# Causal mask moved from TensorE into VectorE's row maximum, last tile counted in two halves, new order and banks

## The diff under test

The fourth product of every score tile, the bf16 identity and the bf16 mask go. A float32 mask of 1024 columns, zero but for its last block, is built once, and VectorE's row maximum becomes a tensor_tensor_reduce: score (PSUM) plus mask (SBUF), scaled by -1, written to a new SBUF tile, with the running minimum (the negated maximum) beside it. The exponential reads that SBUF tile, with scale -1, so the score's bank is free once VectorE is done. The last tile's five comparisons and its gate run in two halves of 64 columns each, in turns, with a semaphore of their own for the right half; the gate of tile 6 goes from VectorE to GpSimd. The order of steps, the banks and the calls of every engine are new throughout. Cut to its core:

```diff
@@ -85,16 +86,16 @@
 
 
     STEPS = {
-        ('M',): 1, ('MODA',): 1, ('T1', 0): 4, ('GA',): 3, ('QBIAS',): 2, ('BROW',): 6, ('T1', 1): 4, ('MODB',): 5,
-        ('Q', 0): 2, ('GB',): 1, ('V', 0): 0, ('T1', 2): 3, ('V', 1): 6, ('Q', 1): 5, ('T1', 3): 7, ('V', 2): 4,
-        ('S', 1): 3, ('S', 0): 2, ('Q', 2): 1, ('Q', 3): 6, ('S', 2): 4, ('S', 3): 7, ('S', 4): 0, ('S', 5): 2,
-        ('PT', 1, 0): 4, ('PT', 2, 0): 5, ('S', 6): 6, ('S', 7): 0, ('PT', 0, 0): 4, ('PT', 5, 1): 5,
-        ('PT', 3, 0): 2, ('A', 2): 3, ('PT', 5, 0): 7, ('A', 1): 6, ('PT', 4, 0): 5, ('A', 0): 2, ('A', 3): 3,
-        ('PT', 6, 0): 4, ('PT', 7, 1): 2, ('PT', 4, 1): 0, ('PT', 6, 1): 1, ('PT', 7, 0): 7, ('A', 4): 6,
-        ('V', 3): 4, ('T2', 0): 1, ('A', 5): 3, ('T2', 1): 4, ('A', 6): 0, ('FC', 0, 0): 6, ('FC', 0, 1): 2,
-        ('A', 7): 7, ('T2', 2): 6, ('FC', 1, 0): 2, ('FC', 1, 1): 3, ('DN', 0): 4, ('DN', 1): 6, ('T2', 3): 1,
-        ('FC', 2, 0): 5, ('FC', 2, 1): 2, ('DN', 3): 3, ('DN', 2): 7, ('FC', 3, 0): 0, ('FC', 3, 1): 4,
-        ('DN', 4): 1, ('DN', 5): 5, ('DN', 6): 7, ('DN', 7): 2,
+        ('M',): 1, ('MODA',): 5, ('QBIAS',): 6, ('T1', 0): 4, ('GA',): 2, ('T1', 1): 0, ('BROW',): 7, ('MODB',): 3,
+        ('Q', 0): 4, ('V', 0): 6, ('V', 1): 5, ('Q', 1): 2, ('T1', 2): 6, ('S', 1): 4, ('S', 0): 0, ('GB',): 1,
+        ('V', 2): 3, ('T1', 3): 6, ('S', 2): 2, ('Q', 2): 5, ('S', 3): 7, ('Q', 3): 1, ('PT', 1, 0): 0, ('S', 4): 3,
+        ('S', 5): 5, ('PT', 3, 0): 7, ('S', 6): 1, ('PT', 0, 0): 7, ('S', 7): 3, ('A', 1): 6, ('PT', 5, 0): 5,
+        ('V', 3): 1, ('PT', 2, 0): 7, ('A', 3): 0, ('PT', 5, 1): 1, ('A', 0): 7, ('PT', 4, 0): 4, ('PT', 4, 1): 2,
+        ('PT', 6, 0): 0, ('PT', 6, 1): 7, ('A', 2): 3, ('A', 5): 6, ('A', 4): 7, ('PT', 7, 0): 0, ('T2', 0): 2,
+        ('A', 6): 5, ('PT', 7, 1): 6, ('T2', 1): 4, ('FC', 0, 1): 2, ('FC', 0, 0): 7, ('A', 7): 0, ('T2', 2): 6,
+        ('FC', 1, 1): 2, ('FC', 1, 0): 3, ('DN', 1): 0, ('DN', 0): 7, ('T2', 3): 4, ('FC', 2, 1): 5, ('FC', 2, 0): 1,
+        ('DN', 3): 6, ('DN', 2): 4, ('FC', 3, 0): 3, ('FC', 3, 1): 1, ('DN', 4): 0, ('DN', 5): 7, ('DN', 6): 1,
+        ('DN', 7): 3,
     }
...
@@ -115,8 +116,7 @@
             return [sem(f"{name}{i}") for i in range(n)]
 
         ident = sb("ident", [P, P])
-        ident16 = sb("ident16", [P, P], BF16)
-        mask16 = sb("mask16", [P, P], BF16)
+        mask = sb("mask", [P, T])
         warm = nc.const_aps.tensor(1.0, (P, BANK), BF16)
         minus_half = sb("minus_half", [P, 2])
...
@@ -155,6 +155,7 @@
         q_h, q_l = sb("q_h", [P, T], F32R), sb("q_l", [P, T], F32R)
         neg_max, row_sum, row_rec = sb("neg_max", [P, NT]), sb("row_sum", [P, NT]), sb("row_rec", [P, NT])
         values = sb("values", [P, NT, D])
+        logits = [sb(f"logits{t}", [P, (t + 1) * P]) for t in range(NT)]
         probs = [sb(f"probs{t}", [P, (t + 1) * P]) for t in range(NT)]
         probs_t = [sb(f"probs_t{t}", [P, t + 1, P]) for t in range(NT)]
         x1 = sb("x1", [P, NT, D])
...
@@ -399,16 +413,14 @@
                 own = slice(t * P, keys)
                 if t < BLOCKS:
                     n = max(keys, PAIR)
-                    three(dst[:, 0:n], q_h[:, own], q_l[:, own], key_h[:, 0:n], key_l[:, 0:n], stop=False)
-                    mm(dst[:, own], ident16[:, :], mask16[:, :], start=False, stop=True).then_inc(step_done, 1)
+                    three(dst[:, 0:n], q_h[:, own], q_l[:, own], key_h[:, 0:n], key_l[:, 0:n]).then_inc(step_done, 1)
                 else:
                     half = keys // 2
                     halves = score_halves(t)
                     for i in range(2):
                         part = slice(i * half, (i + 1) * half)
-                        three(halves[:, i, :], q_h[:, own], q_l[:, own], key_h[:, part], key_l[:, part], stop=i == 0)
-                    mm(halves[:, 1, half - P:half], ident16[:, :], mask16[:, :], start=False, stop=True)\
-                        .then_inc(step_done, 1)
+                        last = three(halves[:, i, :], q_h[:, own], q_l[:, own], key_h[:, part], key_l[:, part])
+                    last.then_inc(step_done, 1)
 
             def transpose_probs(t, h):
                 dst = claim("PT", t, h)
@@ -465,64 +477,64 @@
             keep_busy(8)
             modulation_a()
             keep_busy(1)
+            q_bias_column()
             t1(0)
+            gate_a_rows()
             keep_busy(1)
-            gate_a_rows()
-            q_bias_column()
+            t1(1)
             bias_rows()
-            t1(1)
             modulation_b()
             query(0)
-            gate_b_rows()
             value_rows(0)
-            t1(2)
             value_rows(1)
             query(1)
-            t1(3)
-            value_rows(2)
+            t1(2)
             score(1)
             score(0)
+            gate_b_rows()
+            value_rows(2)
+            t1(3)
+            score(2)
             query(2)
+            score(3)
             query(3)
-            score(2)
-            score(3)
+            transpose_probs(1, 0)
             score(4)
             score(5)
-            transpose_probs(1, 0)
+            transpose_probs(3, 0)
+            score(6)
+            transpose_probs(0, 0)
+            score(7)
+            attend(1)
+            transpose_probs(5, 0)
+            value_rows(3)
             transpose_probs(2, 0)
-            score(6)
-            score(7)
-            transpose_probs(0, 0)
+            attend(3)
             transpose_probs(5, 1)
-            transpose_probs(3, 0)
+            attend(0)
+            transpose_probs(4, 0)
+            transpose_probs(4, 1)
+            transpose_probs(6, 0)
+            transpose_probs(6, 1)
             attend(2)
-            transpose_probs(5, 0)
-            attend(1)
-            transpose_probs(4, 0)
-            attend(0)
-            attend(3)
-            transpose_probs(6, 0)
+            attend(5)
+            attend(4)
+            transpose_probs(7, 0)
+            t2(0)
+            attend(6)
             transpose_probs(7, 1)
-            transpose_probs(4, 1)
-            transpose_probs(6, 1)
-            transpose_probs(7, 0)
-            attend(4)
-            value_rows(3)
-            t2(0)
-            attend(5)
             t2(1)
...
@@ -614,12 +626,8 @@
 
             def exponential(t):
                 act.wait_ge(soft_step[t], 1)
-                if t < BLOCKS:
-                    fn(probs[t][:, :], bank("S", t)[:, 0:(t + 1) * P], ACT.Exp, bias=neg_max[:, t:t + 1],
-                       accum_out=row_sum[:, t:t + 1]).then_inc(soft_step[t], 1)
-                else:
-                    fn(probs[t][:, :].rearrange("p (h n) -> p h n", h=2), score_halves(t), ACT.Exp, bias=neg_max[:, t:t + 1],
-                       accum_out=row_sum[:, t:t + 1]).then_inc(soft_step[t], 1)
+                fn(probs[t][:, :], logits[t][:, :], ACT.Exp, bias=neg_max[:, t:t + 1], scale=-1.0,
+                   accum_out=row_sum[:, t:t + 1]).then_inc(soft_step[t], 1)
 
             def copy_probs(t, h):
...
@@ -826,12 +834,18 @@
                                        ALU.add, ALU.subtract).then_inc(q_low[c], 1)
 
             def maximum(t):
+
+                dve.wait_ge(const_step, 5)
                 dve.wait_ge(*done("S", t))
+                keys = (t + 1) * P
+                masked, allowed = logits[t][:, :], mask[:, T - keys:T]
                 if t < BLOCKS:
-                    v.reduce_max(neg_max[:, t:t + 1], bank("S", t)[:, 0:(t + 1) * P], AX.X, negate=True)\
-                        .then_inc(soft_step[t], 1)
+                    score = bank("S", t)[:, 0:keys]
                 else:
-                    v.reduce_max(neg_max[:, t:t + 1], score_halves(t), AX.XY, negate=True).then_inc(soft_step[t], 1)
+                    score = score_halves(t)
+                    masked, allowed = (a.rearrange("p (h n) -> p h n", h=2) for a in (masked, allowed))
+                v.tensor_tensor_reduce(out=masked, in0=score, in1=allowed, scale=-1.0, scalar=FAR, op0=ALU.add, op1=ALU.min,
+                                       accum_out=neg_max[:, t:t + 1]).then_inc(soft_step[t], 1)
 
             def copy_probs(t, h):
...
@@ -902,60 +916,76 @@
                 gate = gate_row[:, :].unsqueeze(1).to_broadcast([P, PARTS[o][1], D])
                 v.tensor_tensor(y_out[:, own, :], spikes[:, own, :], gate, ALU.mult).then_inc(output_step[o], 1)
 
+            def half_threshold(o, n, h):
+                t, own = PARTS[o][0], slice(h * D // 2, (h + 1) * D // 2)
+                step = right_step if h else output_step[o]
+                if n == 0:
+                    dve.wait_ge(*done("DN", o))
+                    dve.wait_ge(x1_step[t], 3)
+                else:
+                    dve.wait_ge(step, n)
+                v.scalar_tensor_tensor(spikes[:, t, own], bank("DN", o)[:, own], thetas[n], spikes[:, t, own],
+                                       ALU.is_gt, ALU.add).then_inc(step, 1)
+
```

(224 more changed lines are left out.)

6 lines of the change are left out of this document (2 added, 4 removed).

## The computation

```python
h = layernorm(x) * (1 + ca) + sa                  # x: (8, 1024, 128), one 1024x128 per core
q, k, v = h @ Wq.T + bq, h @ Wk.T + bk, h @ Wv.T + bv
attn = q @ k.T; attn[above the diagonal] = -inf   # causal
x = x + ga * (softmax(attn / sqrt(128)) @ v)
h = layernorm(x) * (1 + cb) + sb
y = square(relu(h @ W_fc.T)) @ W_proj.T           # 128 -> 512 -> 128
# 5 steps: mem = 0.9*mem + y - (mem > 1); spike = mem_new > 1; spikes averaged
x = x + gb * mean_of_spikes(y)
# sa, ca, ga, sb, cb, gb come from silu(c) @ wmod; |ga| and |gb| are at least 0.25
```

## Where the time went without the edit

| | |
|---|---|
| measured time, median of 3 runs | 54.88 us (54.55 to 55.95) |
| profiled execution, span of its slowest core (core 2) | 54.0 us |
| span of the other seven cores | 51.6 to 52.5 us |
| mean granted TensorE clock, core 2 / cores 3 to 7 | 0.952 / 1.000 |
| busy on core 2: TensorE, its weight loads | 47.7 us, 43.1 us |
| busy on core 2: VectorE, ScalarE, GpSimd | 39.5, 30.8, 25.0 us |
| chain that ended last: TensorE, VectorE, DMA, GpSimd | 69%, 11%, 6%, 5% |

### Its profile

The page is one execution under the profiler, slowest core; times in us unless marked ns, Lnnn a source line. Parts: engine busy times, 40 slices in busy tenths (PEclk is TensorE's granted clock), DMA queues, the critical chain, the costliest instruction groups (busy, mean ns, idle before and its releaser), DMA issues.

```text
span 54.0 us, 1219 instructions; the slowest of 8 cores (51.6 to 54.0 us)
## 1 busy us (share of the span) xinstructions
PE 47.7 (88%) x355; PEld 43.1 (80%) x355; DVE 39.5 (73%) x149; ACT 30.8 (57%) x73; POOL 25.0 (46%) x52
## 2 busy tenths in 40 slices
PE   4999965899999999999999999999999999998000
PEld 3675515799998798779999999999999999997000
DVE  0017617999338998959999698399799549999950
ACT  0394777460787599985934767766462972820000
POOL 5505280981499100044006496953057395793300
PEclk9999999965599999999999999999999999999985
DMA  0494986100000000000000000000000000003341
GB/s 0 126 267 113 255 171 245 39 0 0 0 12 0 6 6 0 0 0 0 0 0 0 0 12 0 0 6 0 0 0 0 12 0 0 0 0 100 94 144 50
DMA packets 3110, 2.24 MB, mean 41 GB/s; under 512 B 288, under 2 KB 2848, under 8 KB 3104
## 3 DMA queue, kind: packets, MB, share of 16 engines
q1 hardware_dynamic: 2672, 1.77, 12.6%
q10 hardware_dynamic: 432, 0.39, 2.4%
HBM read 1.64 MB, written 0.52 MB: 40 GB/s over the span
## 4 chain that ended last, share of the span: by engine, by line
PE 69%; DVE 11%; DMA 6%; POOL 5%; issue 4%; ACT 1%; DVEq 0%; POOLq 0%
PE psum L427 15%; PE psum L459 10%; PE psum L257 10%; PE psum L259 9%; PE psum L258 9%; PE psum L417 7%; DVE spikes L896 6%; DMA x_in<-x 6%; PE psum L390 5%; DVE stats L793 2%; PE psum L434 2%; POOL rstd L1035 1%; POOL key_l L1058 1%; POOL rstd L1029 1%; PE psum L372 1%
## 5 line engine op out<-in xcount | busy, mean ns | idle before, releaser
L896 DVE SCALAR_TENSOR_TENSOR spikes<-psum,spikes 128x128 f32<-128x128 f32 x40 | 8.9, 284 | 1.6 <-PE psum L459 1.3
L427 PE MATMUL psum<-values,probs_t 128*128 128x128 f32 x72 | 9.2, 276 | 0.0
L427 PEld LDWEIGHTS psum<-values,probs_t 128*128 128x128 f32 x72 | 8.6, 192 | 0.0
L459 PE MATMUL psum<-wproj_sb,act 128*128 128x128 f32 x64 | 7.6, 275 | 0.0
L459 PEld LDWEIGHTS psum<-wproj_sb,act 128*128 128x128 f32 x64 | 7.4, 192 | 0.0
L651 ACT ACTIVATE relu<-psum 128x512 f32<-128x512 f32 x8 | 4.6, 598 | 3.1 <-PE psum L259 2.9
L793 DVE BATCH_NORM_STATS2 stats<-x_in 128x6 f32<-128x128 f32 x8 | 1.9, 282 | 5.2 <-DMA x_in<-x 5.2
L257 PE MATMUL psum<-h_h,wfc_h 128*128 128x256 f32 x16 | 4.9, 304 | 0.0
L417 PE MATMUL psum<-ident,probs 128*128 128x128 f32 x36 | 4.8, 273 | 0.0
L257 PE MATMUL psum<-key_h,q_h 128*128 128x384 f32 (+4 forms) x12 | 4.7, 390 | 0.0
L259 PE MATMUL psum<-h_h,wfc_l 128*128 128x256 f32 x16 | 4.5, 282 | 0.0
(11 more groups left out here) (127 smaller groups left out, 121.9 us busy)
## 6 DMA issues: line engine op xcount, KB each, us to landing
x_in<-x SPq DMA_DIRECT2D x4, 128.0 KB, 5.0
out<-y_out SPq DMA_DIRECT2D x8, 64.0 KB, 1.6
wfc_sb<-w_fc_t SPq DMA_DIRECT2D x1, 256.0 KB, 6.6
wproj_sb<-w_proj_t SPq DMA_DIRECT2D x1, 256.0 KB, 6.8
mod_b_sb<-w_mod_b SPq DMA_DIRECT2D x1, 192.0 KB, 6.5
qk_sb<-w_qk ACTq DMA_DIRECT2D x1, 129.5 KB, 2.9
mod_a_sb<-w_mod_a ACTq DMA_DIRECT2D x1, 128.0 KB, 3.6
gate_v_sb<-w_gate_v ACTq DMA_DIRECT2D x1, 128.0 KB, 6.8
```

The costliest lines, as they stand in the source:

```text
L427: last = mm(dst[:, 0:D], probs_t[t][:, k, :], values[:, k, :], start=k == 0, stop=k == t)
L459: last = mm(dst[:, i * P:(i + 1) * P], act2[c][:, j, own], wproj_sb[:, j, :], start=j == 0, stop=j == NF - 1)
L896: v.scalar_tensor_tensor(spikes[:, own, :], src, thetas[n], spikes[:, own, :], ALU.is_gt, ALU.add)\
```

## A guess before measuring

The prediction took TensorE to bound the score stretch and the chain almost to the end, as long as VectorE keeps up: 54.88 - 0.95 - 0.2 = 53.7 us, put at 53.8 for waits, range 52.7 to 55.0.

## Measured

Run time went up by 3.3%.

The kernel after the change took 56.44 us (median of 4 runs, 56.15 to 57.47), the kernel before 54.72 us on the same chip: ratio 1.033 (95% interval 1.023 to 1.044), or 1.8 us slower. The forecast was 53.8 us. Both profiles have a slow core of about 54 us, but for different reasons: before, one core alone (core 2) lost 1.5 us to a lower clock; after, all cores are late. So the cores are compared by their medians, or core 4 with core 4, which ran at full clock in both.

A forecast was written before the change was run, and what follows sets the result against it.

The forecast's parts named there:

- The term that carried it: Score stretch on TensorE: eight mask products removed, 0.12 us a tile, 0.95 us off the path, with VectorE's fused maximum free.
- The rival for slower: VectorE's fused maximum at half the plain maximum's speed, TensorE waiting, time 57 us; slower by over 2% given 0.11.
- some of it may be lost to waits in the new order: Allowance on the whole sum: waits in the new order move the forecast from 53.7 to 53.8 us.
- The tail: VectorE's comparisons and gates at the end: halves at 0.14 us each, counted as even, at most 0.1 us gained.
- The clock: TensorE's clock in the opening, 0.77 between 8 and 15.4 us on the slowest core; recovery not counted on, only in the range.
- the opening: Start of the kernel: the new order brings the first query a little earlier, counted as 0.2 us.

## Looking back

### Why the prediction was wrong

**The term that carried it held.** The prediction took eight mask products off TensorE's path, at 0.12 us each, for 0.95 us, and counted the fused maximum as free. With the fused maximum alone in the old order, its extra entries made up for by leaving out waits that others imply, the kernel ran 0.8 us faster (ratio 0.986, 0.980 to 0.991), the stretch from the first query to the first up product fell by 0.84 us, and the fused operation took 679 ns at 512 columns against 686 for the plain one. The rival for slower, a fused operation at half speed, did not happen.

**The step that failed: "some of it may be lost to waits in the new order", counted as 0.1 us of a gain of 1.15, with nothing for the instructions themselves.** Against the kernel with the fused operation alone the changed kernel lost 2.6 us, in two parts of about the same size.

**1. The main cause: VectorE's instruction stream became longer, 204 entries instead of 183, and that cost 1.2 us.** With twenty implied waits of VectorE left out of the changed kernel (184 entries) and no operation touched, the ratio fell from 1.033 to 1.011. The instructions come in transfers of 8 KB, and two things happen where one is asked for. VectorE stands still: the low part of the third pair's query, the 60th entry, started 0.52 us behind its input instead of 0.10 on all eight cores, TensorE's fifth score waited for it, and that one wait is the whole 0.48 us that the shorter stream gave back before the up products; the 188th entry, 128 later, in the comparisons behind the end of TensorE, was 0.17 us late, and there the shorter stream gave back 0.19 us. And a store whose issue meets the transfer ends only 0.12 to 0.13 us behind it, so it took 0.56 to 1.58 us instead of 0.43 at most: the last transfer had come after the end of the span (54.2 us) and now came at 49.3 to 50.3 us, among the stores, so the span ended up to 2.86 us behind VectorE instead of 1.98.

That it is the length, and not the waits as such, is shown for the tail and the stores: 21 idle memsets at the start of the old kernel, which also make 204 entries, made it 0.7% slower (ratio 1.007, 1.003 to 1.010) with TensorE's work unmoved, its 188th entry late by the same 0.17 us and its stores held in the same way. For the 0.48 us at the 60th entry it is argued from the 128 entries between the two and from the transfer that follows; no run moved the length alone there. The entries came mostly from what looks like small print in the change: eight reads of the accumulator, eight waits on a constant, and twelve half-width operations for six whole ones. The Trainium skill, Runtime: NRT & Kernel Launch, "Instruction fetch mechanics", describes refills of 16 KiB, 256 instructions, whose cost is mostly hidden; here the transfers are 8 KB, the two pauses lie 128 entries apart, and in this kernel the cost was not hidden. The measurement decides.

**2. The new order of work cost 1.0 to 1.2 us by the traces, and the prediction gave it a gain of 0.2 us.** With the stream short again, the changed kernel stood at a ratio of 1.011 and the old order with the same fused operation at 0.986: 2.6 points or 1.4 us, the halves and the stores included. The medians over the eight cores show four pieces along TensorE's work. 0.41 us lie between the first query and the first up product, where score products that stand behind other steps hold the chain longer, the first one for 0.28 us instead of 0.12; which wait is behind each was not tested. 0.36 us lie ahead of the last transpose: the up products of the second pair of tiles are made in the other order, so GpSimd's square starts 0.5 us earlier, between two pieces of VectorE's last normalisation, which then take 1.32 to 1.37 us instead of 0.60; with the old order of these two products, and of ScalarE's two calls behind them, put back they took 0.60 and 0.35 of the 0.36 us were gone. 0.20 us lie between that transpose and the end of TensorE, and the first query came 0.2 us later than with the fused operation alone, which is within what cores differ by. Those two were not tested.

**The tail** was counted as even, with 0.14 us for a half comparison: measured 0.13 us each, and with the implied waits left out VectorE ended 2.33 us behind TensorE with halves and 2.28 us with the last tile whole. That term was right; what the halves added was entries.

**The clock** was said to decide more than the opening, through the one core that ended 1.5 us behind the others in the old kernel's profile. It stayed up on the slowest core after the change (0.999 instead of 0.952) and that did not help, because the other cores set the time: they ended at 52.8 us or later instead of 51.6 to 52.5, and in most runs of the old kernel no core lay far behind, the slowest ending at 52.0 to 52.6 us and not at 54.0. The sum should have started from those.

### What to carry to other kernels

Count the entries of each engine's stream, waits and accumulator reads too, not only its busy time: where a change moves an instruction transfer into the stores or in front of a piece that another engine waits for, it can cost half a microsecond or more that no row of busy time shows, and leaving out waits that others imply can give it back. When an order is changed together with an operation, measure the operation alone: a sound gain of 0.8 us lay under a loss of 2.6. And look at which operations of VectorE and GpSimd start side by side, as an earlier start of one can double the other.

### What the runs showed of the hardware that was not expected

- VectorE's stream is fetched in 8 KB transfers, and with 204 entries VectorE paused at the same place in every core: ahead of the 188th entry for 0.17 us, in the changed kernel and in the old one with 21 memsets, and in the changed kernel ahead of the 60th as well, for 0.42 us more than usual.
- The issue of a store takes 0.33 to 0.43 us alone and 0.56 to 1.58 us where it meets an instruction transfer; all thirteen long ones of these two kernels that met an 8 KB transfer ended 0.12 to 0.13 us behind it. The 16 KB transfers of q8 do the same (1.06 to 1.38 us on three cores with the short stream, ending 0.34 to 0.39 us behind), and when they come varies by up to 5 us between the cores of one execution (43.0 to 47.9 us after the change). What sets that time is open.
- The fused add, minimum and copy from PSUM runs at the speed of the plain maximum (678 and 686 ns for 512 columns), but its accumulator read is an entry of its own (83 ns).
